# Attention in two halves of the heads that overlap, each slot beginning with a pair's exact scores

**Trace summary.** How to read it: one execution, slowest core, us unless ns; L and a number is a source line. 1 busy time by engine, 2 the same in 40 slices (tenths; PEclk the granted TensorE clock), 3 DMA queues, 4 the chain that set the end, 5 groups by cost and what they waited for, 6 DMA issues and landing times. The chain is left out here.

```text
span 2192.1 us, 35261 instructions
## 1 busy us (share of the span) xinstructions
PE 1861.4 (85%) x12900; PEld 1471.5 (67%) x12900; DVE 1267.0 (58%) x3820; ACT 857.8 (39%) x1611; POOL 102.1 (5%) x96
## 2 busy tenths in 40 slices
PE   4567777678889889688988899698988999999998
PEld 2144444456667679666767698476766899999997
DVE  3776777455656555754656565665655554474444
ACT  2211111135354544235444453345445444454442
POOL 1100000300000000300000101200000000000000
PEclk8555555679889999878998999599899999999999
DMA  4111000100000001100000100100000211112100
GB/s 126 30 38 39 0 0 1 60 1 4 3 5 3 28 19 33 38 1 6 3 5 3 43 12 31 30 3 5 3 5 25 68 47 47 57 52 69 57 28 22
DMA packets 36019, 57.62 MB, mean 26 GB/s; under 512 B 4475, under 2 KB 30406, under 8 KB 35928
## 3 DMA queue, kind: packets, MB, share of 16 engines
q1 hardware_dynamic: 35928, 56.38, 9.2%
HBM read 53.78 MB, written 2.53 MB: 26 GB/s over the span
## 5 line engine op out<-in xcount | busy, mean ns | idle before, releaser
L1083 DVE TENSOR_TENSOR mid_l<-mid,mid_h 128x512 fp32r<-128x512 f32 x216 | 148.6, 691 | 275.7 <-ACT mid L660 274.9
L631 ACT ACTIVATE p_t<-ps 128x1024 f32<-128x1024 f32 x192 | 195.7, 1031 | 235.5 <-PE ps L1557 197.0
L659 ACT ACTIVATE mid_h<-ps 128x512 fp32r<-128x512 f32 x216 | 129.4, 599 | 385.7 <-PE ps L1417 385.7
L1056 DVE TENSOR_REDUCE nmax<-ps 128x4 f32<-128x1024 f32 x192 | 230.3, 1220 | 62.5 <-PE ps L1503 62.5
L1621 PE MATMUL ps<-w_h,mid_h 128*128 128x288 f32 x864 | 257.6, 298 | 6.9 <-DVE mid_l L1083 6.9
L1621 PE MATMUL ps<-w_h,mid_l 128*128 128x288 f32 x864 | 257.0, 298 | 0.0
L1621 PE MATMUL ps<-w_l,mid_h 128*128 128x288 f32 x864 | 256.9, 297 | 0.0
L998 DVE TENSOR_TENSOR h_l<-h,h_h 128x512 fp32r<-128x512 f32 x48 | 33.9, 706 | 284.2 <-ACT h_tl L586 284.1
L1621 PEld LDWEIGHTS ps<-w_h,mid_h 128*128 128x128 f32 x864 | 164.8, 191 | 17.4 <-DVE mid_l L1083 8.2
L1621 PEld LDWEIGHTS ps<-w_l,mid_h 128*128 128x128 f32 x864 | 164.6, 191 | 8.9
L1567 PE MATMUL ps<-p_t,v_sb 128*32 128x256 f32 x1536 | 126.1, 455 | 45.2 <-ACT p_t L631 45.2
(11 more groups left out here) (293 smaller groups left out, 3906.5 us busy)
## 6 DMA issues: line engine op xcount, KB each, us to landing
stage<-in_L_cond_w_dram SPq DMA_DIRECT2D x36, 576.0 KB
stage<-in_L_cond_w_dram SPq DMA_DIRECT2D x36, 144.0 KB
gate_a<-mods_scratch SPq DMA_DIRECT2D x24, 144.0 KB, 2.9
gate<-mods_scratch SPq DMA_DIRECT2D x24, 144.0 KB, 3.3
x_sb<-in_x_dram SPq DMA_DIRECT2D x1, 2304.0 KB, 23.4
stage<-in_L_cond_W_fc_dram SPq DMA_DIRECT2D x4, 576.0 KB
out_dram<-x_sb SPq DMA_DIRECT2D x4, 576.0 KB, 4.1
w_nat<-in_L_cond_W_dram SPq DMA_DIRECT2D x1, 2268.0 KB
```

What stands on the lines that cost most here:

```text
L631: act.activation(p_t[:, p % PSLOTS, :, :, :], pair_banks(2 + 2 * (p % 2)).rearrange("p i (m t) -> p i m t", m=LT), ACT.Exp, scale=SCALE).t ...
L659: act.activation(mid_h[:, m % RING, :], ps[:, 2 + m % 2, :], ACT.Gelu_apprx_tanh)
L1056: V.tensor_reduce(nmax[:, :, 2 * p:2 * p + 2, ONE].rearrange("p l i -> p i l"), pair_banks(max_bank[p]).rearrange("p i (l t) -> p i l t", ...
L1083: V.tensor_tensor(mid_l[:, m % RING, :], mid32[:, m % RING, :], mid_h[:, m % RING, :], ALU.subtract).then_inc(s["m_lo"], 1)
```

**Timings so far.**

| what | before |
|---|---|
| median of three runs | 2192.04 us (2190.01 to 2194.8) |
| the profiled execution's own time, its span | 2194.11 us, 2192.1 us |
| TensorE (PE) busy in the span | 1861.4 us, 85% |
| VectorE (DVE) busy | 1267.0 us, 58% |
| ScalarE (ACT) busy | 857.8 us, 39% |
| row maxima, one on VectorE | 1220 ns, 192 of them |
| exponential of one pair, one on ScalarE | 1031 ns, 192 of them |
| exact scores, idle time before them put down to exponentials | 28.1 us in the span |

**Computes.**

```
ada = silu(c) @ W_ada + b_ada            # six vectors for each batch
h = layernorm(x) * (1 + scale) + shift
q, k, v = split(h @ W_qkv + b_qkv)       # 16 heads of 18 channels
attn = softmax(q @ k.T / sqrt(18))       # 256 x 256 for each head
x = x + gate * ((attn @ v) @ W_proj + b_proj)
h = layernorm(x) * (1 + scale2) + shift2
x = x + gate2 * (gelu(h @ W1 + b1) @ W2 + b2)
```

**Patch.** Attention is cut into slots of half a batch's heads. While the exact scores, exponentials and values of one half run, the projections, rough scores and maxima of the next half run between them: the second half of the same batch in the first slot, the first half of the next batch in the second. Each slot begins with a pair's exact scores, and each projection of q or k stands behind one such pair. Exact scores now have one pair of PSUM banks (2, 3), rough ones another (4, 5), the products with the values one bank (6), and all small outputs share bank 7. The low part of q and k is formed on VectorE out of PSUM, so ScalarE's second copy of each goes away. The values v_sb are kept twice, h of successive batches lies in two buffers, and normalised input is prepared two batches ahead. All loops over batches are unrolled. At a layer's start the projections of batch 0 no longer wait for the feed-forward part before to drain; the rough scores do.

```diff
-        v_sb = sb("v_sb", [P, LT, H, HP])
+        v_sb = sb("v_sb", [P, 2, LT, H, HP])
...
-        max_bank = [2, 2, 2, 4, 2, 4, 2, 4]
-        max_before = [max([i for i in range(p) if max_bank[i] == max_bank[p]], default=None) for p in range(PAIRS)]
+        EXACT, MAXIMA, OUT, MISC = 2, 4, 6, 7
+        def next_unit(l, b):
+            u = b + 2
+            return (u * LT, u, 0, u % 2) if u < B else ((u - B) * LT, u - B, u - B, 0)
...
@@ TensorE: the old order
-                    qk(0, 0)
-                    qk(1, 0)
-                    if not first:
-                        output(t - 1)
-                    qk(0, 1)
-                    scores(0)
-                    if not first:
-                        output_transpose(t - 1)
-                    qk(1, 1)
-                    scores(1)
-                    v(0)
-                    scores(2)
-                    v(1)
-                    scores(3)
-                    if not first:
-                        project(t - 1, 0)
-                    scores(4)
-                    maxima(0)
-                    scores(5)
-                    if not first:
-                        project(t - 1, 1)
-                    scores(6)
-                    scores(7)
-                    for p in range(PAIRS):
-                        pair_scores(p)
-                        if p == 0:
-                            maxima(1)
-                        if p % 2 and p > 1:
-                            values(p // 2 - 1)
-                        if p == NEXT_AT:
-                            pe.wait_ge(s["t_xd"], t * LT + 1)
-                            transposes(units_m[l] if last_turn else b + units_a[l] + 1, 0)
-                    if last_turn:
-                        transposes(units_m[l] + 1, 1)
-                    values(G - 1)
@@ TensorE: the new order
+                def scores(b, p):
+                    t, g = b + l * B, p // 2
+                    if p % 4 == 0:
+                        pe.wait_ge(s["t_qe"], t * 4 + p // 2 + 2)
+                        pe.wait_ge(s["t_nma"], t * 2 + p // 4)
+                    else:
+                        pe.wait_ge(s["t_mxd"], t * PAIRS + p)
+                    for lt in range(LT):
                         for i in range(2):
+                            j = p % 2 * 2 + i
+                            r = slice(j * HP, (j + 1) * HP)
+                            last = pe.matmul(ps[:, MAXIMA + i, lt * T:(lt + 1) * T],
+                                             q_r[r, g, lt * P:(lt + 1) * P], k_r[r, g, :], start=True, stop=True)
+                    last.then_inc(s["t_mx"], 1)
+                def maxima(b, half):
+                    t = b + l * B
+                    pe.wait_ge(s["t_mxd"], t * PAIRS + (half + 1) * PAIRS // 2)
+                    for g in (2 * half, 2 * half + 1):
                         for lt in range(LT):
+                            last = pe.transpose(ps[:, MAXIMA, (g % 2) * T + lt * P:(g % 2) * T + (lt + 1) * P],
+                                                nmax[:, lt, g * HJ:(g + 1) * HJ, :].rearrange("p h e -> p (h e)"), ident[:])
+                    last.then_inc(s["t_nm"], 1)
+                def pair_scores(b, p):
+                    t, g = b + l * B, p // 2
+                    if p % 4 == 0:
+                        pe.wait_ge(s["t_nma"], t * 2 + p // 4 + 1)
+                        pe.wait_ge(s["t_lo"], t * 4 + p // 2 + 2)
+                    pe.wait_ge(s["t_exp"], t * PAIRS + p)
+                    for m in range(LT):
+                        for n, (kk, qq) in enumerate(((k_r, q_r), (k_r, q_lo), (k_lo, q_r))):
                             for i in range(2):
                                 j = p % 2 * 2 + i
                                 r = slice(j * HP, (j + 1) * HP)
+                                last = pe.matmul(ps[:, EXACT + i, m * T:(m + 1) * T], kk[r, g, m * P:(m + 1) * P],
+                                                 qq[r, g, :], start=(n == 0), stop=(n == 2))
+                    last.then_inc(s["t_s"], 1)
+                def values(b, g):
+                    t = b + l * B
+                    pe.wait_ge(s["t_exp"], t * PAIRS + 2 * g + 2)
+                    pe.wait_ge(s["t_ve"], t * LT + LT)
+                    pe.wait_ge(s["t_pve"], t * 2 + g // 2)
+                    for m in range(LT):
+                        for j in range(HJ):
+                            r = slice(j * HP, (j + 1) * HP)
+                            last = pe.matmul(ps[r, OUT, (g % 2) * T:(g % 2 + 1) * T], v_sb[:, b % 2, m, g * HJ + j, :],
+                                             p_t[:, (t * PAIRS + 2 * g + j // 2) % PSLOTS, j % 2, m, :],
+                                             start=(m == 0), stop=(m == LT - 1))
+                    last.then_inc(s["t_pv"], 1)
+                def next_h(b):
+                    pe.wait_ge(s["t_lo"], (b + 1 + l * B) * 4 + 2 if b + 1 < B else (l + 1) * B * 4)
+                    if b == B - 1:
+                        pe.wait_ge(s["t_oTe"], (l + 1) * B - 1)
                         pe.wait_ge(s["n_hi"], units_m[l] + 1)
+                    transposes(units_a[l] + b + 2, b % 2)
+                def first_half(b):
+                    before = b - 1 + l * B
+                    pair_scores(b, 0)
+                    qk(b, 0, 1)
+                    pair_scores(b, 1)
+                    qk(b, 1, 1)
+                    scores(b, 4)
+                    if b:
+                        output(before, 0)
+                    values(b, 0)
+                    pair_scores(b, 2)
+                    scores(b, 5)
+                    if b:
+                        output(before, 1)
+                    pair_scores(b, 3)
+                    scores(b, 6)
+                    if b:
+                        pe.wait_ge(s["t_lo"], (b + l * B) * 4 + 4)
+                        output_transpose(before)
+                    values(b, 1)
+                    scores(b, 7)
+                    if b:
+                        project(before, 0)
+                    if b == B - 1:
+                        next_h(b)
+                    maxima(b, 1)
+                def second_half(b):
+                    more, inside = b + 1 < B, b >= 0
+                    if inside:
+                        pair_scores(b, 4)
+                    if more:
+                        qk(b + 1, 0, 0)
+                    if inside:
+                        pair_scores(b, 5)
+                    if more:
+                        qk(b + 1, 1, 0)
+                    if b < 0 and l:
+                        pe.wait_ge(s["m_gelu"], FIRST[l] * FT)
+                        pe.wait_ge(s["m_fr"], FIRST[l] * CT)
+                    if more:
+                        scores(b + 1, 0)
+                        next_h(b)
+                    if inside:
+                        values(b, 2)
+                        pair_scores(b, 6)
+                    if more:
+                        scores(b + 1, 1)
+                    if b > 0:
+                        project(b - 1 + l * B, 1)
+                    if inside:
+                        pair_scores(b, 7)
+                    if more:
+                        scores(b + 1, 2)
+                        v(b + 1, 0)
+                    if inside:
+                        values(b, 3)
+                    if more:
+                        scores(b + 1, 3)
+                        v(b + 1, 1)
+                        maxima(b + 1, 0)
+                second_half(-1)
+                for b in range(B):
+                    first_half(b)
+                    second_half(b)
@@ ScalarE: the new order
...
+                def first_half(b):
+                    if b == 0 and l:
+                        act.wait_ge(s["m_x"], l * CHUNKS * CT)
+                    exponential(b, 0)
+                    projected(b, 0, 1)
+                    exponential(b, 1)
+                    projected(b, 1, 1)
+                    for p in (2, 3):
+                        exponential(b, p)
+                    if b:
+                        output_transposed(b - 1 + l * B)
+                    half_out(b, 0)
+                def second_half(b):
+                    more, inside = b + 1 < B, b >= 0
+                    if inside:
+                        exponential(b, 4)
+                    if more:
+                        projected(b + 1, 0, 0)
+                    if inside:
+                        exponential(b, 5)
+                    if more:
+                        projected(b + 1, 1, 0)
+                    for k in range(KM + 1):
+                        prepare(b, k)
+                        if inside and k < KM:
+                            exponential(b, 6 + k)
+                    if more:
+                        values_out(b + 1, 0)
+                    if inside:
+                        half_out(b, 1)
+                    if more:
+                        values_out(b + 1, 1)
@@ VectorE: the new order
...
```

(157 more changed lines are left out.)

114 lines of the change are left out of this document (31 added, 83 removed).

**Forecast.** TensorE was taken to set the time: 30.6 us of full-speed work plus about 5.5 us of waits, 36.1 us per batch. Saving 31 us over 24 batches and perhaps 10 us at layer starts gave 2150 us, between 2100 and 2195.

**After the run.** Change in run time: +0.66%.

| | before | after |
|---|---|---|
| median of 11 runs each | 2194.89 us (2190.01 to 2198.36) | 2207.35 us (2201.44 to 2226.92) |
| ratio, after to before | | 1.0066, 95% interval 1.0041 to 1.0091 |
| the profiled execution's own time, its span | 2194.11 us, 2192.1 us | 2202.09 us, 2200.1 us |

A forecast was written before the change was run, and what follows sets the result against it.

The forecast's parts named there:

- the clock was to stay up and give back 2.1 us per batch: TensorE after its 2.12 us wait for an exponential: filling it keeps full speed, returning 2.1 us per batch.
- The new waits: TensorE in each batch: new short waits and switches between narrow and full matmuls, together about 5.5 us over 30.6.
- The waits for VectorE's addition: Two half ends per batch, TensorE waiting after transposing maxima: estimated 1.6 and 0.9 us.
- the two for copies behind projections: Twice per batch, scores right behind a projection wait for its copy of 0.60 us: 1.3 us.
- Overlapping the halves shortens a batch: Next batch's projections and row maxima fill the long wait: batch from 37.41 to 36.1 us, 31 us over 24 batches.
- Two layer starts were to give 10 us: Two layer starts project before the feed-forward part drains: perhaps 10 us gained.
- VectorE's in-order queue: Layer norm and updates between maxima hold TensorE at half ends: batch 38.5 us, kernel 2218 us; slower given 0.15.

**Why the prediction was wrong.**

The forecast was 2150 us, 42 us less; the kernel became 12.5 us slower, and lies outside the range of 2100 to 2195 us.

**The step that failed: the clock was to stay up and give back 2.1 us per batch.** The main cause of the measured outcome is TensorE's clock. The new order takes away the one long wait of 2.12 us per batch, but leaves waits of 1.26 and 0.79 us for VectorE's addition where a half slot's row maxima are transposed (a half slot is the work on half of a batch's heads), and 0.69 us behind the second projection of each half. The granted clock still falls to half in some half slots, which then take 1.5 or 2.9 us more (18.59 instead of 17.09 us, 21.17 instead of 18.32 us); the last half slot of a layer, with nothing beside it, takes 19.74 us at 0.66. With spare transposes in the waits of 1.26 and 0.79 us alone, which add work and shorten nothing, the kernel took 2168.85 us, and with more of them in the last half slot 2153.70 us: 53.7 us below the changed kernel. In the profiled runs the 21 batches behind each layer's first took 789.95 us before, 773.15 us after and 733.92 us (244.24 + 244.25 + 245.43) with these spare transposes. So 39 of the 56 us that the new order would have saved over the old in these batches went back to the clock. The spread of the runs goes with the clock as well, as far as the profile shows it: the listed clocks of the runs of after fall from 0.855 at 2201.44 us to 0.843 at 2226.92 us.

That 2153.70 us lies close to the forecast is chance: its batches gain 56.0 us over the old order where the forecast had 31 us, and its layer starts and feed-forward part lose 14.6 and 11.6 us where the forecast had a gain of 10 us and nothing.

The prediction treated the clock as bound to that one long wait. That was wrong for the kernel before, too. With the long wait filled and nothing else, it took 2200.98 us with its batch still at 37.41 us: the half-speed stretch moved and now begins behind two waits of 0.63 and 0.23 us. Only with the shorter waits filled as well did its batch fall to 35.23 us and the kernel to 2159.42 us, and even then three of the 21 batches lost 4.4 us each to a fall with no wait over 0.24 us ahead of it. That waits let the clock fall is shown by what filling them gave back; what decides about a single fall stays open. The Trainium skill's page Perfetto Trace Analysis (section Matmul Optimizations) says that the matmul engine scales its power with utilization, so that matmuls should be issued back to back in batches; these traces agree, by 37.41 against 35.23 us for a batch of the old order, except in those three batches.

**The new waits: sized well.** A batch was put at 30.6 us of work and 5.5 us of waits, 36.1 us. Where the clock holds, it took 35.44 us, of which TensorE was busy for 30.50 us and idle for 4.9 us. The waits for VectorE's addition cost 2.05 us (2.5 us forecast) and the two for copies behind projections about 1.4 us (1.3 us).

**"Overlapping the halves shortens a batch": not by itself.** The forecast let a batch fall from 37.4 to 36.1 us and took the clock's return for a gift of the overlap. At full clock the old order needs 35.23 us and the new 35.43 us. The overlap replaces 4.7 us of idle time per batch by 4.9 us; what there was to win lay in the clock, and could be had with either order: the old order's 21 batches, with their waits filled, took 31.4 us less, about the 31 us that the forecast expected of the change in 24 batches.

**Two layer starts were to give 10 us: the filling of the pipeline was put at nothing.** From a layer's start to the end of its first batch the new order takes 12.8, 3.3 and 2.8 us more, 19.0 us in all, because that stretch now also holds half of the next batch, with nothing to overlap for the first half. Part of this is work moved, not lost, and should come back in the last half slot: with the spare transposes, at full clock, that takes 14.87 us in layer 1, against 18.3 us for one with a next batch beside it. Without them, at its slow clock, it takes 19.74 us, and the stretch behind it gives back 4.3 us over three layers. The earlier projections at the starts of layers 2 and 3 do not help by themselves: in layer 2 TensorE then waits 13.3 us for VectorE, which is still gating and adding the feed-forward result, as it waited 12.8 us before. That these two layers lose less than layer 1 goes with VectorE's new order: there the first row maximum begins 1.2 us behind the update of x, where a layer norm stood between them before and made it 8.4 us. This was read from the traces and not tried by itself.

**Not foreseen: the feed-forward part, 9.6 us.** Its pass before each of the next two layers now normalises four tiles instead of two (1.5 us of shift at that point in each), and the next projection weights are split by GpSimd at its head instead of during attention, which delays VectorE's layer norm and, through a 4.04 us wait and a fall of the clock, TensorE in layer 2. With the spare transposes in attention this loss stays (11.6 us), so it is apart from the falls there; its two causes were read from the traces and not tried.

**The rival named, VectorE's in-order queue,** forecast a batch of 38.5 us by longer waits. The end came out on its side, by another way: the waits have the lengths that were forecast, and moving the update of x behind the addition, which shortens one of them by 0.47 us, gave 23 us (2184.13 us), of which the wait itself accounts for about 10 us; the rest goes with fewer falls of the clock.

Unrolled code was not the reason: the kernel before with its loops unrolled took 2192.81 us, ratio 0.9994 (0.9974 to 1.0013).

**What to carry to other kernels.**

Where TensorE is busy for most of the span (here 84%) but its granted clock is under 1.00, ask of every stretch at half speed which waits came before it, and do not take the longest wait for the only one: filling one can just move the fall. Compare two orders of work at equal clock before crediting one of them; spare transposes in the waits are a cheap test: here they were worth 34 us to the old order and 54 us to the new, more than the whole reordering. A pipeline across stages pays at its start and its end; with eight batches in a layer and three layers, that is to be summed beside the gain per batch.

**What the runs showed of the hardware that was not expected.**

- Added work made the kernel faster: transposes that no result reads, seven in 0.93 us, brought 2207.35 us to 2153.70 us, because the granted clock of the batches and, but for a part of it in layer 3, of the last half slots went to 1.00.
- The fall comes some time behind its wait and not at it: after a wait of 1.26 us ending at 647.45, TensorE ran at full speed until about 649.3 and then at half speed to about 656. The same kernel shows the same wait in other slots without a fall, so a single row of a wait doesn't tell whether it will cost the clock.
- The clock can fall without such a wait: in the old order with its waits filled, TensorE was busy for 12.55 of 13 us, with no wait over 0.24 us, and then ran at half speed for 10.24 us. Three of 21 batches show such a fall.
- VectorE operations on four columns took 0.84 and 0.73 us instead of 0.17 us while GpSimd was splitting weights. The Trainium skill's page SBUF — State Buffer (section SBUF: two separate sides) says that the two engines share a pair of ports that one of them holds for a whole instruction; the trace agrees in time: the two operations end at 1247.49 and 1248.25, just as two operations of GpSimd that read SBUF end at 1247.46 and 1248.22. No run here took GpSimd's work away to show it.
- The same is seen at a higher price at the start of layer 2, in both kernels: eight VectorE operations on 128x288 take 16.3 us while GpSimd splits weights (busy for 15.85 of 16.23 us in the changed kernel); an addition of the same form takes 0.46 us at 1261.02. TensorE's wait of about 13 us at that point lies behind them.
